# Four-layer transformer chain: mask products of the transposed scores in row tiles of 64

## The diff under test

The identity and the transposed mask are each cut into two halves of 64 contraction rows. Head `e` takes its half from partitions 64e to 64e + 63, so the first head's first product uses rows 0 to 63 and the second head's rows 64 to 127; a second product for each head then uses the other half, from copies with halves swapped (`identS`, `maskS`). The identity's copy is loaded once for each block, the mask's is made by two DMAs of SBUF to SBUF when the last quarter of the mask is transposed. The int32 mask is loaded and converted in two halves through a buffer half as large.

```diff
@@ -145,7 +145,8 @@
     for u in range(QT):
         out += [(u * h + 1, "oT", 0, u - 1), (u * h, "stack", 0, u + 3),
                 (u * h, "split", 0, u + 1), (u * h + 1, "m", 0, u + 1), (u * h + 1, "mrows", 0, u + 1)]
-    out += [(6, "len", 1, 0), (h + 6, "len", 1, 1), (6, "maskld", 1, 0), (10, "maskcv", 1, 0)]
+    out += [(6, "len", 1, 0), (h + 6, "len", 1, 1), (4, "maskld", 1, 0), (7, "maskcv", 1, 0),
+            (9, "maskld", 1, 1), (13, "maskcv", 1, 1)]
     out += [(h + 1, "q", 1, 1), (h + 2 * step, "k", 1, 1), (2 * h + 1, "V", 1, 0), (2 * h + 2 * step, "V", 1, 1)]
     out += [(2 * h + n * step, "mT", 1, n) for n in range(QT)]
     out += [(2 * h, "cnld", 2, 0), (2 * h, "tokens", 2, 0), (2 * h + 2 * step, "norms", 2, 0),
@@ -464,9 +466,13 @@
         oTn = sb("oTn", [P, 2, KB, P], F32)
         rinv = sb("rinv", [P, heads, 1], F32)
         if masked:
-            maski = sb("maski", [P, QT, S], I32)
+            maski = sb("maski", [P, 2, S], I32)
             maskb = sb("maskb", [P, 2, QT, S], BF16)
             maskT = sb("maskT", [P, 2, QT, S], BF16)
+            maskS = sb("maskS", [P, 2, QT, S], BF16)
+            identS = sb("identS", [P, P], BF16)
+            for _ in range(2):
+                c_swap.mark("identS", number)
         if length:
             cn = sb("cn", [P, QT, D], F32)
             amax = sb("amax", [P, 2, QT], F32)
@@ -534,9 +540,12 @@
             if kind == "kvld":
                 c_kv.mark(j)
             if kind == "maskld":
-                c_mask.mark(j)
+                c_mask.mark(j, n)
             if kind == "maskcv":
-                c_maskb.mark(j)
+                c_maskb.mark(j, n)
+            if kind == "mT" and n == QT - 1:
+                for _ in range(2):
+                    c_swap.mark(j)
             if kind == "len":
                 c_qz.mark(j, n)
                 c_pen.mark(j, n)
@@ -625,6 +634,11 @@
             sp.dma_start(stacks[ROW_PEN:P:64, :, 0, :].bitcast(F32),
                          same(fixed[0:2, 1 if length else 0, :], GS)).then_inc(c_static, 16)
             sp.wait_ge(c_static, 48 * (number + 1))
+            if masked:
+                for r in range(2):
+                    sp.dma_start(identS[64 * r:64 * r + 64, :], io["identb"][64 - 64 * r:128 - 64 * r, :])\
+                        .then_inc(c_swap.sem, 16)
+                sp.wait_ge(*c_swap.at("identS", number))
             for kind, j, n in work:
                 if kind == "stack":
                     stack(j)
@@ -642,9 +656,14 @@
                                  .rearrange("o (q p) d -> p (o q) d", p=P)).then_inc(c_cn.sem, 16)
                 if kind == "maskld":
                     _, b, a, _ = stage_of(j)
-                    sp.wait_ge(*c_maskb.at(j - 1))
-                    sp.dma_start(maski[:, :, :], io[f"mask{a.mask}"][b:b + 1, :, :]
+                    sp.wait_ge(*c_maskb.at(*((j, 0) if n else (j - 1, 1))))
+                    sp.dma_start(maski[:, :, :], io[f"mask{a.mask}"][b:b + 1, n * 2 * P:(n + 1) * 2 * P, :]
                                  .rearrange("o (q p) n -> p (o q) n", p=P)).then_inc(c_mask.sem, 16)
+                if kind == "mT" and n == QT - 1:
+                    sp.wait_ge(*c_rA.at("mT", j, n))
+                    for r in range(2):
+                        sp.dma_start(maskS[64 * r:64 * r + 64, j % 2, :, :],
+                                     maskT[64 - 64 * r:128 - 64 * r, j % 2, :, :]).then_inc(c_swap.sem, 16)
                 if kind == "wload":
                     st, b, _, _ = stage_of(j)
                     before = ORDER[ORDER.index(st) - 1]
@@ -716,9 +735,9 @@
                                        rs4[:, :].unsqueeze(2).to_broadcast([P, QT, D]), ALU.mult)\
                         .then_inc(c_normed.sem, 1)
                 if kind == "maskcv":
-                    pool.wait_ge(*c_mask.at(j))
+                    pool.wait_ge(*c_mask.at(j, n))
                     pool.wait_ge(*c_rD.at("S", 4 * (j - 2) + 3, halves - 1, 1))
-                    pool.tensor_scalar(maskb[:, j % 2, :, :], maski[:, :, :], 0.0, BIG, ALU.is_equal, ALU.mult)\
+                    pool.tensor_scalar(maskb[:, j % 2, 2 * n:2 * n + 2, :], maski[:, :, :], 0.0, BIG, ALU.is_equal, ALU.mult)\
                         .then_inc(c_maskb.sem, 1)
                 if kind == "ln":
                     st, b, a, k = stage_of(j)
@@ -766,12 +785,17 @@
                 q0 = a.since(kb)
                 if a.mask is not None and u == 0 and h == 0:
                     pe.wait_ge(*c_rA.at("mT", m, QT - 1))
+                    pe.wait_ge(*c_swap.at(m))
                 for e in range(2):
-                    out = scores_bank(j, h)[:, e, :]
                     if a.causal:
-                        last = pe.matmul(out[:, q0:q0 + P], causal[:, :], identb[:, :], start=False, stop=True)
-                    if a.mask is not None:
-                        last = pe.matmul(out, identb[:, :], maskT[:, m % 2, kb, :], start=False, stop=True)
+                        last = pe.matmul(scores_bank(j, h)[:, e, q0:q0 + P], causal[:, :], identb[:, :],
+                                         start=False, stop=True)
+                for c in range(2):
+                    for e in range(2):
+                        at = slice(64 * e, 64 * e + 64)
+                        if a.mask is not None:
+                            last = pe.matmul(scores_bank(j, h)[:, e, :], (identS if c else identb)[at, :],
+                                             (maskS if c else maskT)[at, m % 2, kb, :], start=False, stop=(c == 1))
                 if a.causal or a.mask is not None:
                     last.then_inc(c_st.sem, 1)
 
@@ -876,7 +900,7 @@
                                              wt[:, k, kb, WV:WO], start=(kb == 0), stop=(kb == KB - 1))
                 if kind == "mT":
                     if n == 0:
-                        pe.wait_ge(*c_maskb.at(j))
+                        pe.wait_ge(*c_maskb.at(j, 1))
                     for qt in range(QT):
                         last = pe.matmul(out[:, qt * P:(qt + 1) * P], maskb[:, j % 2, qt, n * P:(n + 1) * P],
                                          identb[:, :], start=True, stop=True)
@@ -1018,7 +1042,7 @@
                     qt, p = divmod(n, couples)
                     w = a.width(qt)
                     if a.mask is not None and u == 0 and n == 0:
-                        dve.wait_ge(*c_maskb.at(m))
+                        dve.wait_ge(*c_maskb.at(m, 1))
                     for e in range(2):
                         out = negm[:, j % 3, qt, 2 * p + e:2 * p + e + 1]
                         sc = bank("S", j, n, e)[:, 0:w]
```

More of the change, by code:

```diff
@@ L298, in build @@
     c_maskb = tally("c_maskb")
+    c_swap = tally("c_swap", 16)
     c_qz = tally("c_qz")
```

## The program it belongs to

```python
# L1, self and cross
scores = jnp.einsum('bhqd,bhkd->bhqk', q, k) / jnp.sqrt(jnp.float32(DK))
scores = jnp.where(mask[:, None, :, :] == 0, NEG, scores)      # L2: -1e+20
attn = jax.nn.softmax(scores, axis=-1)
out = jnp.einsum('bhqk,bhkd->bhqd', attn, v)
```

## Where the time went without the edit

| what | value |
| --- | --- |
| median of 3 runs | 2989.23 us |
| profiled execution, own time | 2997.16 us |
| its span | 2995.0 us |
| granted TensorE clock, mean | 0.915 |
| granted clock, 856 to 1480 us and 2000 to 2590 us (masked attention) | 0.99 and 1.00 |
| PE busy | 2606.3 us (87%) |
| DVE busy | 1861.8 us (62%) |
| ACT busy | 1397.8 us (47%) |
| POOL busy | 618.8 us (21%) |
| matmuls of the mask products (line 774) | 1024, 310.7 us busy |

### Its profile

One profiled execution on the slowest core, in us unless ns is written; L12 is line 12 of the kernel. 1 busy time (PEld: TensorE's weight loads), 2 busy tenths in 40 slices (PEclk: granted clock), 3 DMA queues, 4 the chain that ended last, 5 costly groups with the idle time before them and its releaser, 6 DMA issues. The chain is left out here.

```text
span 2995.0 us, 42083 instructions
## 1 busy us (share of the span) xinstructions
PE 2606.3 (87%) x15038; PEld 1439.1 (48%) x15038; DVE 1861.8 (62%) x4519; ACT 1397.8 (47%) x1919; POOL 618.8 (21%) x637
## 2 busy tenths in 40 slices
PE   5988878885499999999799999499999999785886
PEld 2444433333234444444499999334444444374543
DVE  3566677774467776767356776277777777443454
ACT  1433344454035555555436877145555555431333
POOL 1011111112611111110103565202222111123022
PEclk7888888888679999999799999689999999897999
DMA  5112112210212232321004787412232321001432
GB/s 163 42 37 65 48 46 55 52 34 1 62 48 75 53 94 66 87 66 34 29 29 146 221 220 189 97 49 78 61 91 61 87 66 34 1 1 23 99 74 53
DMA packets 100520, 212.29 MB, mean 71 GB/s; under 512 B 18376, under 2 KB 34632, under 8 KB 99032
## 3 DMA queue, kind: packets, MB, share of 16 engines
q1 hardware_dynamic: 91480, 197.53, 24.3%
q0 software_dynamic: 8832, 12.06, 2.3%
HBM read 100.34 MB, written 12.58 MB: 38 GB/s over the span
## 5 line engine op out<-in xcount | busy, mean ns | idle before, releaser
L920 ACT ACTIVATE probT_a<-scores 128x1024 f32<-128x1024 f32 (+3 forms) x832 | 785.1, 949 | 843.0 <-PE scores L774 470.9
L1029 DVE CUSTOM_DVE_ANT_0 ring<-ring,maskb_a 128x512 f32<-128x512 f32 x1024 | 681.8, 719 | 205.2 <-PE ring L791 178.4
L791 PE MATMUL ring<-stacks_a 64*128 64x512 f32 (+7 forms) x1664 | 454.3, 424 | 75.8 <-DVE negm_a L1027 23.9
L812 PE MATMUL outputs<-probT_a,V_a 128*32 128x512 f32 (+6 forms) x3328 | 452.6, 588 | 23.9 <-ACT probT_a L920 11.7
L1027 DVE TENSOR_REDUCE negm_a<-ring 128x1 f32<-128x512 f32 (+3 forms) x640 | 329.7, 563 | 153.9 <-PE ring L797 112.7
L756 PE MATMUL scores<-stacks_a 64*128 64x512 f32 (+7 forms) x1664 | 416.1, 481 | 0.0
L756 PEld LDWEIGHTS scores<-stacks_a 64*128 64x128 f32 (+1 forms) x1664 | 166.5, 188 | 462.7 <-issue 342.3
L791 PEld LDWEIGHTS ring<-stacks_a 64*128 64x128 f32 (+1 forms) x1664 | 242.0, 196 | 181.9 <-DVE negm_a L1027 66.8
L774 PE MATMUL scores<-maskT_a,identb 128*128 128x512 bf16 x1024 | 310.7, 385 | 0.0
L727 POOL TENSOR_TENSOR ve<-mv,epsilon 128x1 f32<-128x1 f32 x80 | 15.2, 190 | 1110.7 <-DVE mv L1004 1110.7
L1073 DVE SCALAR_TENSOR_TENSOR parts_a<-ring,wcol,parts_a 128x512 fp32r<-128x512 f32 x112 | 84.0, 750 | 234.2 <-ACT parts_a L954 234.2
(11 more groups left out here) (210 smaller groups left out, 3600.4 us busy)
## 6 DMA issues: line engine op xcount, KB each, us to landing
stacks_a<-parts_a SPq DMA_DIRECT2D x672, 128.0 KB
raw<-in_moew SPq DMA_DIRECT2D x92, 512.0 KB, 4.4
maski_a<-in_mask SPq DMA_DIRECT2D x16, 1024.0 KB, 5.3
wt<-in_w SPq DMA_DIRECT2D x7, 1024.0 KB, 4.9
kvT_a<-in_ctxT SPq DMA_DIRECT2D x12, 512.0 KB, 3.5
stacks_a<-fixed_a SPq DMA_DIRECT2D x4, 1024.0 KB
wrow<-in_row SPq DMA_DIRECT2D x7, 512.0 KB, 6.0
stacks_a<-mrow_a SPq DMA_DIRECT2D x224, 8.0 KB
```

Of the source, the lines that this page charges most:

```text
L791: last = pe.matmul(bank("S", j, n, e)[:, 0:w], Q[rows, g, qt * P:(qt + 1) * P], K[rows, g, 0:w], start=True, stop=not a.causal)
L812: last = pe.matmul(OB[x * slot:(x + 1) * slot, q0:S], V[:, m % 2, kb, c:c + slot], probT[:, kb % 2, x, q0:S], start=(kb == 0), stop=(kb == ...
L920: act.activation(probT[:, kb % 2, 2 * p:2 * p + 2, q0:S], scores_bank(j, n)[:, :, q0:S], ACT.Exp, bias=0.0, scale=-1.0).then_inc(c_exp.sem, 1)
L1029: least = dve.tensor_tensor_reduce(sc, sc, maskb[:, m % 2, qt, :], 1.0, BIG * 2, ALU.add, ALU.min, out)
```

## Timing with the edit

Change in run time: +0.88%.

| | before | after |
| --- | --- | --- |
| median | 3000.68 us (7 runs, 2981.24 to 3003.65) | 3024.11 us (7 runs, 3013.79 to 3028.33) |
| ratio | 1 | 1.0088, 95% interval 1.0069 to 1.0107 |
| profiled execution, own time / span | 2997.16 / 2995.0 us | 3023.39 / 3021.3 us |
| PE busy | 2606.3 us | 2600.2 us |
| DVE busy | 1861.8 us | 1857.9 us |

What follows compares the result with a forecast made beforehand. TensorE was taken to bound the masked stretches (busy 1177.29 of 1,214 us). 0.22 us in each of 512 half steps is 113 us; 55%, 62 us, less 5 us of start is about 57 us: 2932 us, range 2875 to 2995.

Steps and rivals of the forecast that it cites:

- The forecast gain of 57 us: Whole kernel: 55% of 113 us of TensorE, 62 us, less 5 us of start, giving 2932 us.
- That the mask products of two heads would run side by side in row tiles of 64: Masked half steps on TensorE: two pairs of mask products at 0.21 us replace two products at 0.21 us.
- The way to the slow side: Mask products don't overlap: 0.85 us against 0.43, adding 0.2 us x 512, about 3090 us; slower by over 1%: 0.13.
- That is 0.22 us in each of 512 half steps, 113 us of TensorE: Mask products: drain after query scores (about 0.11 us) and unhidden mask load (about 0.11) go in every half step.
- That the minima of VectorE cap the gain: Pair of half steps: 3.76 us, four masked minima take 3.44 us, so at most 0.3 of 0.44 us is gained.
- 55% of the gain: Share of TensorE's 113 us taken to reach the kernel's end: 62 us.
- Less 5 us of start: Start of two blocks: the mask comes in two serial loads, costing a few us, taken as 5 us.
- That the clock would not change: Masked stretches: granted clock 0.99 to 1.00, so 2.4 GHz, expected to stay.
- The swapped copies: Mask copies: a 0.5 MB swap per batch, asked for ten half steps ahead; no time given for it.

## Review

### Why the prediction was wrong

The main cause of the measured outcome: the change also moved the conversion of the int32 mask on GpSimd ahead of the last layer-norm tile of the batch before, and that stalls TensorE for up to 4.6 us at each of six batch boundaries of layer L2. With the first conversion moved behind the layer norm (and the second load and conversion a little later), the row tiles and copies kept, the kernel took 3001.07 us, 1.0023 of before (0.9998 to 1.0047), instead of 1.0088. With the conversion left early and the 128-row mask products put back, it took 3028.76 us, 1.0102 of before: as slow as the change. The forecast gain of 57 us is missing for a second reason: the row tiles themselves brought about nothing.

Point by point:

- **That the mask products of two heads would run side by side in row tiles of 64: right.** Pairs of bfloat16 products start 0.22 us apart, so four row-tile products take as long as two 128-row ones. The way to the slow side that the prediction named, products that don't overlap and a time of 3090 us, did not happen.
- **"That is 0.22 us in each of 512 half steps, 113 us of TensorE": this step failed.** It added 0.11 us for the drain ahead of the mask products and 0.11 us for a mask load that nothing hides, and did not count the change of tile shape that comes behind them. Ahead of them about 0.1 us went (0.33 to 0.24 us from query scores to mask products, medians); behind them, with a projection or a transpose next, about 0.1 us came (0.44 to 0.54). The second 0.11 us was never there in that case: 0.44 us before is the two products alone, and only with key scores or products with V next was it 0.54. 128-row work follows in 360 of the 512 half steps. Where that is a projection or a transpose (252 of them), there are as many changes of row tiles as before; a half step with other work on both sides took 1.109 us before and 1.112 after. Only 152 half steps are followed by another one directly, and there two changes go.
- **That the minima of VectorE cap the gain: they do, but not in the way that the sum had it.** It added up VectorE's time, 4 x (0.719 + 0.142) = 3.44 us of the 3.76 us of a pair of half steps. The two overlap: one minimum's readout runs beside the start of the next minimum, minima in a row start 0.65 us apart, and four take about 2.6 us. VectorE had time left. What binds is how long one bank is held: the fourth query score of two consecutive half steps waits for a ring of three PSUM banks, so for the first minimum, 1.24 us after the first query score, before and after. Before, this already made the second half step 0.14 us longer (1.25 us, and 1.11 with shortened minima). After, the first half step took 0.83 us instead of 1.20 and the next one 1.62 instead of 1.25. I took 55% of the gain as reaching the end; about none did. With the minima cut to 128 of 512 columns, which leaves part of the row minimum out, the same row tiles brought 27.2 us (2946.81 to 2919.66 us), so they do have a gain, about a quarter of the 113 us, and in this kernel the wait for VectorE's first minimum takes it.
- **"Less 5 us of start" as the price of the split load: this step failed too, and it gave the sign.** I read the new timetable as more transfers at the start of a block, and did not ask which queue entries the earlier conversion overtakes. The start cost 1.6 us (first exponential of L1 at 858.3 instead of 856.7 us, of L2 at 1969.3 instead of 1969.4). In layer L1, whose stages end without such a layer norm, a batch takes 77.6 us before and 77.7 after; in layer L2 it takes 80.7 before and 85.4 after, 27.3 us in sum over six boundaries.
- **That the clock would not change: nearly right.** In the masked stretches it was 0.99 (856 to 1480 us) and 0.98 of full speed (2000 to 2620 us), against 0.99 and 1.00. At each of the six stalls it fell to 1.2 GHz for some 3.5 us (6.5 us at the first), and four projection products took 2.95 us instead of 1.99. Of the 4.7 us of a boundary some 3.5 are TensorE's longer wait (28.3 us over seven waits instead of 7.4; six of the seven are longer) and about 1 us is this slower stretch.
- **The swapped copies cost nothing that shows**: they are in the kernel that took 1.0023 of before. That holds within its interval, up to 0.5%; the copies were not tried alone.

### What to carry to other kernels

Count the changes of tile shape over the whole order of work, ahead of the new piece and behind it: a shape that fits its left neighbour often breaks with its right one, and only where both are of its shape is something saved. Before a saving on one engine is put into a sum, follow it to the next wait that is already almost met; here a half step of 1.25 us beside others of 1.11 was sign enough. Where two instructions' durations are added up as an engine's time, look first whether they overlap; their starts tell. And when a timetable entry on an in-order queue moves earlier, list what it overtakes: a 3.6 us instruction that nobody waits for stopped two other engines by standing in front of two short ones (0.19 and 0.56 us).

### What the runs showed of the hardware

- With one of two row tiles held up, the other goes on. In 179 of 512 half steps the second turn of mask products on one half of the rows started before the first turn on the other half, which is ahead of it in the program (starts 1210.30, 1210.52, 1210.63 and 1210.86 us in one of them). The Trainium skill, "TensorEngine Tiling (Array Packing)", Key Properties, says that tiles operate independently, and the trace agrees. The same skill, "TensorE: Matmul & The Clock Gate", Part 2, says that only weight loads are pulled ahead and matmuls stay in program order; between row tiles the starts in this trace show otherwise, and the measurement decides.
- A change between row tiles of 64 and 128-row work cost about 0.1 us each time, whichever way round (0.33 us from query scores to mask products with it, 0.24 without; 0.54 and 0.44 us from mask products to a projection or a transpose).
- Idle times of TensorE of 4.3 to 4.6 us in a stretch at 2.4 GHz came with some 3.5 us or more near 1.2 GHz each time, six of six. The length of shorter ones did not decide it: behind 1.15 to 1.16 us the clock fell at four places of seven in one execution, behind 1.06 us at one of seven in the kernel before (2547.18 us), and behind 1.39 to 1.41 us at none of six. What decides between them was not found.
- A 512-column minimum on VectorE took 0.72 us and its readout 0.14, but in a row they started 0.65 us apart.
